# Four tiles of hidden units per TensorE batch, and y turned in its own bank, in two GELU mixture-of-experts stages

**Profiler page.** How to read it: one execution, slowest core, us unless ns; L and a number is a source line. 1 busy time by engine, 2 the same in 40 slices (tenths; PEclk the granted TensorE clock), 3 DMA queues, 4 the chain that set the end, 5 groups by cost and what they waited for, 6 DMA issues and landing times. The chain is left out here.

```text
span 1131.2 us, 21777 instructions
## 1 busy us (share of the span) xinstructions
PE 887.4 (78%) x6760; PEld 576.6 (51%) x6760; DVE 736.2 (65%) x1956; ACT 637.6 (56%) x1295; POOL 283.1 (25%) x313
## 2 busy tenths in 40 slices
PE   4877134999999916688888948996867999977497
PEld 2766121899999915556666633343542333324232
DVE  7798789344444446778888867776585444445775
ACT  5665200444444435588888836875655777756353
POOL 3011400777777714400000020012130000005200
PEclk9677555999999957579999977998687999988699
DMA  4222160100001020101111000001000000000000
GB/s 127 62 65 70 28 106 1 27 22 22 22 22 25 19 88 1 38 29 57 40 53 56 29 19 1 1 0 31 27 1 1 1 0 0 0 1 22 1 1 37
DMA packets 25268, 32.62 MB, mean 29 GB/s; under 512 B 11583, under 2 KB 14666, under 8 KB 24815
## 3 DMA queue, kind: packets, MB, share of 16 engines
q1 hardware_dynamic: 20206, 27.50, 8.4%
q0 software_dynamic: 4992, 4.22, 1.5%
HBM read 19.31 MB, written 4.91 MB: 21 GB/s over the span
## 5 line engine op out<-in xcount | busy, mean ns | idle before, releaser
L1162 ACT ACTIVATE hid_stage<-ps,b_col_sb 128x512 f32<-128x512 f32 x192 | 122.8, 684 | 47.4 <-PE ps L1103 47.2
L1776 DVE SCALAR_TENSOR_TENSOR routed_hid_stage<-ps,routed_act_stage 128x512 f32<-128x512 f32 (+1 forms) x117 | 70.5, 603 | 112.2 <-ACT routed_act_stage L1560 112.2
L1560 ACT ACTIVATE routed_act_stage<-ps 128x512 f32<-128x512 f32 x117 | 69.8, 597 | 95.9 <-PE ps L1849 95.9
L1859 PE MATMUL ps<-w_sb,routed_hid_stage 128*128 x936 | 117.5, 269 | 0.0
L1849 PE MATMUL ps<-routed_x_stage,w_sb 128*128 128x256 f16 x858 | 114.2, 275 | 0.8 <-ACT routed_x_stage L1568 0.6
L1859 PEld LDWEIGHTS ps<-w_sb,routed_hid_stage 128*128 128x128 f32 x936 | 113.6, 192 | 1.4
L1103 PE MATMUL ps<-x_sb,w_sb 128*128 (+1 forms) x384 | 105.2, 393 | 5.2 <-ACT hid_stage L1162 5.2
L1120 PE MATMUL ps<-hid_stage,w_sb 128*64 128x512 f32 x384 | 105.4, 627 | 0.0
L412 POOL TENSOR_TENSOR st_sb<-st_sb,neg_half_sb 128x4 f32 (+1 forms) x32 | 37.5, 1172 | 268.6 <-DVE st_sb L407 268.6
L1195 DVE TENSOR_TENSOR gated_stage<-ps,rt_sb 128x512 f32<-128x512 f32 x64 | 44.2, 690 | 87.3 <-PE ps L1135 86.9
L1614 POOL DMA_INDIRECT routed_got_stage<-expert_rows,take_stage x78 | 80.3, 1029 | 81.5 <-DVE give_stage L1753 57.9
(11 more groups left out here) (396 smaller groups left out, 1874.1 us busy)
## 6 DMA issues: line engine op xcount, KB each, us to landing
w_stage_sb<-f_w SPq DMA_DIRECT2D x32, 176.0 KB, 3.1
x_sb<-w_sb SPq DMA_DIRECT2D x16, 256.0 KB, 2.4
rt_sb<-vals_stage SPq DMA_DIRECT2D x16, 256.0 KB, 2.3
rel_bias_sb<-bias_bands SPq DMA_DIRECT2D x16, 128.0 KB
w_stage_sb<-f_w SPq DMA_DIRECT2D x14, 128.0 KB, 2.9
w_sb<-f_w SPq DMA_DIRECT2D x1, 1536.0 KB
routed_got_stage<-expert_rows,take_stage POOLq DMA_INDIRECT x78, 2.5
expert_out<-routed_rows_stage,give_stage POOLq DMA_INDIRECT x78, 2.2
```

Of the source, the lines that this page charges most:

```text
L1162: nc.scalar.activation(hid[:, n % RING, :], ps[:, n % H_BANKS, :], func, bias=b1_col[:, b:b + 1], scale=UNSCALE).then_inc(h_act, 1)
L1560: nc.scalar.activation(act_h[:, n, :], ps[:, H1 + (q + n) % 2, :], ACT.Silu, scale=UNSCALE).then_inc(h_act, 1)
L1776: last = nc.vector.scalar_tensor_tensor(hid[:, q % 2, n, 0:full], ps[:, H3 + (q + n) % 2, 0:full], UNSCALE, act_h[:, n, 0:full], ALU.mult, ...
L1859: last = nc.tensor.matmul(ps[:, Y + q % 2, h * C:(h + 1) * C], hid[:, q % 2, n, a * BLK + h * P:a * BLK + (h + 1) * P], w2[:, bass.ds(e * ...
```

**Starting point.**

- median of three runs: 1133.6 us
- profiled execution, its own time: 1133.02 us
- its span: 1131.2 us
- mean granted TensorE clock: 0.852
- 128-unit stage, GELUs: 689.6 us to about 772 us
- 256-unit stage, GELUs: 859.4 us to about 1006 us
- TensorE busy from 935 to 955 us: 19.85 us, granted clock 1.00

**Reference program.**

```python
# x: 4096 tokens x 64, normalized; W1: 8 x 64 x H, W2: 8 x H x 64; H = 128 (block 1), 256 (block 2)
out = zeros_like(x)
for e in range(8):
    h = gelu(x @ W1[e] + b1[e], approximate=False)
    out = out + w_dense[:, e:e + 1] * (h @ W2[e] + b2[e])
# w_dense: softmax of the router's logits; two of eight are kept in each token, the others are 0
x = x + out
...
x = x + conv(layernorm_over_channels(x))      # the next block's token mixer
```

**Modification.** Both stages now go in steps of four tiles: two pairs in the 128-unit stage, one pair in the 256-unit stage. The four tiles have four banks. On TensorE a step is up of the next four tiles, turn of the pairs of the step before, the normalization's turn if due, and down of this step's pairs. The turned y goes back into the bank that y came from; there are three such banks in rotation in the 128-unit stage and two in the 256-unit stage. Down therefore waits until VectorE has read the bank's earlier turned y. ScalarE's step is the copies of y of the step before, the square of the normalization, and then four GELUs. VectorE's normalization operations are regrouped around its adds. In the 128-unit stage all groups are unrolled; the 256-unit stage keeps a loop over groups.

```diff
-            J, LAG, H_BANKS, RING = TPP * NP, 1, 2, 8
-            Y, YT, LOGITS = 2, 4, 7
+            J, BATCH, RING = TPP * NP, 4, 8
+            STEPS, PPB = J // BATCH, BATCH // TPP
+            LOGITS, Y0, Y_RING = 7, 4, 3
+            UNROLLED = PPB > 1
...
+            def y_bank(p, pair):
+
+                return Y0 + (pair - 1) % Y_RING if UNROLLED else Y0 + p % 2
+
+            def y_before():
+                return Y_RING if UNROLLED else 2
...
             def run(eng, step):
-                for i in range(DEPTH):
-                    for k in range(J):
-                        step(i, k)
-                with eng.Fori(DEPTH, GROUPS - 1) as i:
-                    for k in range(J):
-                        step(i, k)
-                for k in range(N_COPY + 1):
-                    step(GROUPS - 1, k)
+                for i in range(GROUPS - 1 if UNROLLED else DEPTH):
+                    for s in range(STEPS):
+                        step(i, s)
+                if not UNROLLED:
+                    with eng.Fori(DEPTH, GROUPS - 1) as i:
+                        for s in range(STEPS):
+                            step(i, s)
+                for s in range(N_AT + 3):
+                    step(GROUPS - 1, s)
...
+                    def up(n, count, g):
                         col = expert_tile[n] * P
                         xg = x16[:, bass.ds(g * GTOK, GTOK)]
-                        if later(count, H_BANKS):
-                            pe.wait_ge(h_act, count + (a0 - H_BANKS))
+                        if later(count, BATCH):
+                            pe.wait_ge(h_act, count + (a0 - BATCH))
                         for part in range(2):
-                            last = nc.tensor.matmul(ps[:, n % H_BANKS, :], w16[:, part, col:col + P], xg,
+                            last = nc.tensor.matmul(ps[:, n % BATCH, :], w16[:, part, col:col + P], xg,
                                                     start=(part == 0), stop=(part == 1))
                         last.then_inc(h_ps, 1)
...
+                    def down(p, pair, g):
+                        before, bank = y_before(), y_bank(p, pair)
+                        if later(pair, before):
+                            pe.wait_ge(added, pair * 3 + (m0 - 3 * before - 2))
                             pe.sem_inc(pe_passed, 1)
+                        for m in range(TPP // 2):
+                            pe.wait_ge(h_act, pair * TPP + (a0 - TPP + 2 * m + 2))
+                            for half in range(2):
+                                n = p * TPP + 2 * m + half
+                                at_w2 = expert_tile[n] * C
+                                last = nc.tensor.matmul(ps[half * C:(half + 1) * C, bank, :],
+                                                        w2[:, at_w2:at_w2 + C], hid[:, n % RING, :],
+                                                        start=(m == 0), stop=(m == TPP // 2 - 1),
+                                                        skip_group_check=True)
+                        last.then_inc(y_ps, 1)
+
+                    def turn(p, pair, g):
                         pe.wait_ge(y_copied, pair + y0)
                         for t in range(TPG):
-                            last = nc.tensor.transpose(ps[:, YT + p % 2, t * P:(t + 1) * P],
+                            last = nc.tensor.transpose(ps[:, y_bank(p, pair), t * P:(t + 1) * P],
                                                        y_sb[:, p % 2, t * P:(t + 1) * P], idn[:, :])
                         last.then_inc(yt_ps, 1)
 
-                    def step(i, k):
-                        up(i, k)
-                        down(i, k)
-                        turn(i, k)
-                        if (g := group_of(k, i, N_TURN)) is not None:
+                    def step(i, s):
+                        for tile in batch_tiles(s, i, 1):
+                            up(*tile)
+                        for pair in batch_pairs(s, i, 1):
+                            turn(*pair)
+                        if (g := group_of(s, i, N_AT + 2)) is not None:
                             norm.turn(pe, g)
-
-                    up(0, -1)
+                        for pair in batch_pairs(s, i, 0):
+                            down(*pair)
+
+                    for tile in batch_tiles(-1, 0, 1):
+                        up(*tile)
                     run(pe, step)
...
-                    def step(i, k):
-                        hidden(i, k)
-                        y_copy(i, k)
-                        if (g := group_of(k, i, N_SQUARE)) is not None:
+                    def step(i, s):
+                        for pair in batch_pairs(s, i, 1):
+                            y_copy(*pair)
+                        if (g := group_of(s, i, N_AT + 1)) is not None:
                             norm.square(act, g)
-                        if (g := group_of(k, i, N_COPY)) is not None:
+                        for tile in batch_tiles(s, i, 1):
+                            hidden(*tile)
+                        if (g := group_of(s, i, N_AT + 2)) is not None:
                             norm.copy(act, g)
...
+                    def step(i, s):
+                        if (g := group_of(s, i, N_AT + 1)) is not None:
+                            norm.sum_squares(dve, g)
+                            norm.variance(dve, g)
+                        for pair in batch_pairs(s, i, 1):
+                            add(*pair)
+                        if (g := group_of(s, i, N_AT + 1)) is not None:
+                            norm.scale(dve, g)
+                        if (g := group_of(s, i, N_AT)) is not None:
+                            norm.sum(dve, g)
+                            norm.mean(dve, g)
+                            norm.centre(dve, g)
```

More of the change, by code:

```diff
@@ L1035, in late_experts, with group_of @@
             gates = rt[:, 2, :, :]
[L1037 to L1045, removed]
+            N_AT = STEPS
+            DEPTH = (N_AT + 2) // STEPS
+            def group_of(s, i, off):
+                if (s - off) % STEPS:
                     return None
-                r = (k - off) // J
+                r = (s - off) // STEPS
                 if isinstance(i, int) and not 0 <= i + r < GROUPS:
@@ L1050, in group_of, with batch_tiles, batch_pairs @@
                 return i + r
-            def tile_of(k, i, lag):
-                n = k + lag
+            def batch_tiles(s, i, ahead):
+                n = (s + ahead) * BATCH
                 if isinstance(i, int) and not 0 <= i * J + n < J * GROUPS:
[L1056 to L1064, removed]
+                    return []
+                return [((n + u) % J, i * J + (n + u + 1), i + n // J) for u in range(BATCH)]
+            def batch_pairs(s, i, behind):
+                q = (s - behind) * PPB
+                if isinstance(i, int) and not 0 <= i * NP + q < NP * GROUPS:
+                    return []
+                return [((q + v) % NP, i * NP + (q + v + 1), i + q // NP) for v in range(PPB)]
+            def y_bank(p, pair):
+                return Y0 + (pair - 1) % Y_RING if UNROLLED else Y0 + p % 2
+            def y_before():
+                return Y_RING if UNROLLED else 2
             def later(count, n):
@@ L1102, in up @@
                         for part in range(2):
-                            last = nc.tensor.matmul(ps[:, n % H_BANKS, :], w16[:, part, col:col + P], xg,
+                            last = nc.tensor.matmul(ps[:, n % BATCH, :], w16[:, part, col:col + P], xg,
                                                     start=(part == 0), stop=(part == 1))
                         last.then_inc(h_ps, 1)
[L1107 to L1131, removed]
-                            pe.sem_inc(pe_passed, 1)
+                    def down(p, pair, g):
+                        before, bank = y_before(), y_bank(p, pair)
+                        if later(pair, before):
+                            pe.wait_ge(added, pair * 3 + (m0 - 3 * before - 2))
+                            pe.sem_inc(pe_passed, 1)
+                        for m in range(TPP // 2):
[8 more added lines that the diff above has]
+                        last.then_inc(y_ps, 1)
@@ L1152, in _, with hidden, y_copy @@
                     nc.scalar.activation(rt[:, 1, :, :], rt[:, 1, :, :], ACT.Exp).then_inc(exp_done, 1)
[L1154 to L1159, removed]
+                    def hidden(n, count, g):
                         act.wait_ge(h_ps, count + v0)
                         b = expert_tile[n]
-                        nc.scalar.activation(hid[:, n % RING, :], ps[:, n % H_BANKS, :], func,
+                        nc.scalar.activation(hid[:, n % RING, :], ps[:, n % BATCH, :], func,
                                              bias=b1_col[:, b:b + 1], scale=UNSCALE).then_inc(h_act, 1)
[L1165 to L1168, removed]
+                    def y_copy(p, pair, g):
                         if later(pair, 2):
@@ L1171, in y_copy @@
```

(28 more changed lines are left out.)

**Effect.** The kernel now needs 1.7% less time.

The changed kernel takes 1111.63 us (median of ten runs, 1107.86 to 1120.93), against 1130.73 us for the kernel before in the same comparison (ten runs, 1129.17 to 1135.88). The ratio is 0.9834, with a 95% interval of 0.9804 to 0.9864. The forecast also started from 1133.6 us, the median of three runs, which is 2.9 us above the ten runs here; of the 9.9 us between 1121.5 and 1111.63, 7.1 are the larger gain and 2.9 the start. The profiled execution has a span of 1110.5 us, 20.7 us under the one before.

What follows compares the result with a forecast made beforehand. TensorE was taken to bound both GELU stages; savings of 4.5 and 8 us, less 1 for waits, with start and end cancelling, gave 1133.6 - 12 = 1121.5 us, range 1114 to 1130.

Steps and rivals of the forecast that it cites:

- The price of a change: TensorE's switches between up, down and turn: fewer save 4.5 us in the 128-unit stage, 8 us in the 256-unit stage.
- that 0.05: On TensorE, some 0.05 of the turn's 0.49 us is lost between kinds of work, not needed by its matmuls.
- the earlier start: At each GELU stage's start, four banks let TensorE fill two more tiles during ScalarE's table load, worth about 1 us each.
- the coarser last batch: At each stage's end, two pairs copied, turned and added after the last down take back about 1 us.
- The 1 us taken off for waits: In the 128-unit stage TensorE leads only narrowly, so 1 us of the gain is taken off for waits.
- the other side: ScalarE's copies and square or three y banks stall TensorE 0.5 us in 48 steps: 24 us, about 1145; slower 0.11.

**Why the prediction was right in direction and too small.**

**What carried the gain.** The forecast held TensorE to be the bound of both stages, full of work that is not waiting for others, and put the whole gain on TensorE changing less often between its three kinds of matmul (up, down, turn). That is the main cause of the outcome: by the rows, the new order is worth 15.0 of the 19.2 us that the two stages gained. With the batches, the four banks and the unrolling kept, and only TensorE's order put back to two tiles up, turn, part of down, two tiles up, the rest of down, the kernel took 1129.57 us against 1111.63, and its ratio to the kernel before was 0.9982 with an interval of 0.9960 to 1.0004. Of what it lost, 4.0 and 9.6 us are the order in the two stages, and about 3.4 us are a wait for VectorE in front of the normalization's turn, which that order issues earlier. Banks and batches without the order gained nothing clear of the noise.

**The price of a change.** It was read as 0.28 us for every two pairs in the 128-unit stage (measured 4.92 to 4.58, so 0.34, times 16 is 5.4 us and not 4.5) and 0.25 us for a pair in the 256-unit stage (measured 4.44 to 4.14, so 0.30, times 32 is 9.6 us and not 8). So this term of the sum was 12.5 us and measured 15.0. The rows show where the price lies: on both sides of a block of down, and not at every change of kind. Into down, from up, from turn or from the normalization's turn, about 0.09 us are lost; out of it, about 0.15; from up to turn nothing (eight up matmuls take 1.74 us, 0.22 each). A step of either stage now has one block of down in place of two, which is worth about 0.25. The rest, 0.09 and 0.05, stood at the turns: a turn right behind a down took 0.05 us more than its four matmuls need (0.49 against 0.44), and now every turn stands behind an up. The forecast had seen that 0.05, but left it in the 256-unit stage and took it off only once for two pairs in the 128-unit stage.

**Why down costs this stays open.** The profile labels up and turn 128*128 and down 128*64, so a change of the array's shape suggests itself. The label alone does not explain it. From the turns of y (128*128) to the normalization's turn (128*64) nothing is lost: eight take 0.88 us, from 731.13 to 732.01. In the kernel before, where it did not wait, the two up matmuls (128*128) ahead of it took 0.43 us and it took 0.44 up to the next up. Yet from the normalization's turn to down, both 128*64, 0.53 us pass where 0.44 are needed. In the Trainium skill, TensorEngine Tiling (Array Packing), Key Properties, it says that changing the tiling mode drains TensorE; the trace agrees for up and down, if the label is that mode, and does not for the turns. Neither a wait nor a change of data type makes it alone: the second pair's down has its own wait, and yet the eight matmuls of two pairs take 1.87 us, 0.86 more than the 1.01 of four; and from up (fp16) to turn (fp32) nothing is lost. What goes with the loss each time is that the first weight load behind the change does not run ahead: at down it starts with its matmul (732.54 us both), at the normalization's turn 0.11 us ahead of it (731.90 and 732.01). No run separates the cause.

**The step that failed: a term that was left out.** The forecast's sum has no term for the normalization's turn: it counted it among TensorE's work and took it as the same before and after. In the kernel before it stood between the two tiles of an up, and there it cost 0.82 us in a group of the 128-unit stage (3.28 us for the pair that held it, 2.46 for one without). TensorE was waiting: VectorE's scaling of the group ended at 738.43 us and the turn began at 738.54, while the profile called the idle time "issue". In the changed kernel it stands behind the turn of y, after the scaling is done, and costs 0.45; and in the sixth group of the kernel before, where the scaling was done in time, it cost 0.44 at its old place. Moving this one turn one tile later in the kernel before, and nothing else, gave 1127.21 us against 1132.58, ratio 0.9951 with an interval of 0.9930 to 0.9972, so 3.2 to 7.9 us. By the rows the waits make 3.7 us (five of 0.38 in the 128-unit stage, six of 0.30 in the 256-unit stage). This and the 2.5 us of the price of a change are most of the 7 us by which the sum fell short.

**The start and the end.** The forecast let the earlier start (two more tiles while ScalarE loads its table) and the coarser last batch cancel. Over both stages they did, as far as the rows tell: the order and the waits make 5.4 and 1.9 us in the 128-unit stage, which gained 5.9, and 9.6 and 1.8 us in the 256-unit stage, which gained 13.3, so the ends cost about 1.4 us in one and gave about 1.9 in the other. No run tested them by themselves.

**The 1 us taken off for waits, and the other side.** The fear was that ScalarE's copies and square ahead of the GELUs, or the three banks for y, would make TensorE wait 0.5 us in every step, and 1 us was taken off for waits. The profile of the changed kernel shows nearly nothing of it, between 700 and 765 us (waiter, released by, total, times, longest; L1121 is down, L1130 turn, L1188 the multiplication by the gates, L1163 the copy of y):

```profile
PE ps L1121 <- DVE gated_stage L1188: 0.3, 1, 0.3
PE ps L1130 <- ACT y_sb_stage L1163: 0.2, 1, 0.2
```

But the margin is one bank wide. With two banks for y in that stage in place of three, the profile of that kernel shows, between 700 and 770 us:

```profile
PE ps L1121 <- DVE gated_stage L1188: 9.5, 18, 0.6
```

and the 128-unit stage took 108.1 us in place of 93.4, the kernel 1132.22, as slow as before the change. So one half of that fear, the banks, is real, and the third bank keeps it away; the other half, ScalarE's copies and square, cost 0.2 us in that stretch.

**What stays open.** The similarity stage, whose code is the same, took 70.6 us before and 68.5 after, and between 66.5 and 72.0 over the five kernels. Its duration goes roughly with the granted clock (66.5 and 66.8 us at 0.81, 68.5 at 0.80, 70.6 at 0.72, 72.0 at 0.74). From the profiles before and after, that stage:

```profile
785.10:855.70 70.60, 53.49 (x321) 33.33 (x322) 47.79 (x99) 42.72 (x87) 17.20 (x15) 0.72 0.08 24
```

```profile
779.50:848.00 68.50, 49.10 (x320) 31.07 (x321) 48.08 (x99) 42.86 (x87) 17.26 (x15) 0.80 0.08 24
```

The same matmuls kept TensorE busy for 53.5 us at a mean clock of 0.72 and 49.1 at 0.80. Whether the change shifts that stage to a better moment or each run draws its own was not tested; about 2 us of the gain have that uncertainty. Runs of the changed kernel alone spread from 1107.86 us at a mean clock of 0.858 to 1120.93 at 0.845.

**What to carry to other kernels.**

When TensorE is the bound and alternates between kinds of matmul, read from the timeline what each change costs (start to start, less what the matmuls need), and give the dear ones fewer places: here one block of down fewer in each of 48 steps was worth about 0.25 us each, and with the turns moved behind up 15 of 19 us. Batching needs banks on both sides, so check for each bank that the engine that reads it last is done before the next step comes round; one bank fewer took the whole gain back. And a small operation that is due once in a group, such as a turn of another engine's result, belongs behind the point where that result is surely ready: compare its start with the end of its producer, even where the profile says "issue".

**What the runs showed of the hardware.**

- At full granted clock about 0.09 us were lost into a block of down (128*64, fp32) and 0.15 out of it. Between turns labelled 128*128 and 128*64 nothing was lost (eight in 0.88 us), and eight up matmuls followed by turns took 1.74 us, 0.217 each, with nothing lost in between. The Trainium skill, TensorE: Matmul & The Clock Gate, Part 2, gives 216 ns for 512 columns back to back; the trace agrees.
- Idle time of TensorE that the profile puts down to "issue" was, in front of the normalization's turn, the wait for VectorE: the producer ended 0.10 and 0.11 us before the turn's first matmul, in two kernels, and with the producer done 0.30 us ahead the idle time was gone.
- A stage with the same code varied from 66.5 to 72.0 us between kernels, with its mean granted clock between 0.81 and 0.72. A difference of 2 or 3 us between two single executions says little here without the table by stage.
